# One block for the router and the experts, image by image

**Profile.** One profiled execution on the slowest core, in us unless ns is written; L12 is line 12 of the kernel. 1 busy time (PEld: TensorE's weight loads), 2 busy tenths in 40 slices (PEclk: granted clock), 3 DMA queues, 4 the chain that ended last, 5 costly groups with the idle time before them and its releaser, 6 DMA issues. The chain is left out here.

```text
span 2377.2 us, 35188 instructions
## 1 busy us (share of the span) xinstructions
PE 2077.1 (87%) x10756; PEld 1203.9 (51%) x10756; DVE 1574.3 (66%) x1957; ACT 1388.0 (58%) x2101; POOL 647.5 (27%) x795
## 2 busy tenths in 40 slices
PE   6479999977999996678999999999999985569998
PEld 2368888866888884323333333323323333545555
DVE  4767777766777775677778878776666534645655
ACT  4367777756777774235566666777776762224333
POOL 3222422432233233421232120000000002056666
PEclk9589999977999997579999999999999996589999
DMA  3000000000000000100000000000000001088885
GB/s 82 0 1 0 0 0 0 0 0 0 0 0 0 0 0 12 31 12 13 14 14 8 14 15 1 8 1 8 8 8 8 8 8 34 9 168 173 164 172 110
DMA packets 54477, 65.61 MB, mean 28 GB/s; under 512 B 20035, under 2 KB 30947, under 8 KB 54371
## 3 DMA queue, kind: packets, MB, share of 16 engines
q1 hardware_dynamic: 53651, 64.10, 13.2%
q10 hardware_dynamic: 720, 0.13, 0.0%
HBM read 52.10 MB, written 2.36 MB: 23 GB/s over the span
## 5 line engine op out<-in xcount | busy, mean ns | idle before, releaser
L1421 DVE TENSOR_REDUCE ca.peaks<-ca.pM 128x2 f32<-128x1024 f32 (+3 forms) x576 | 628.1, 1132 | 268.0 <-PE ca.pM L1152 151.6
L1317 ACT ACTIVATE ca.probs<-ca.pS 128x512 f32<-128x512 f32 (+3 forms) x1152 | 591.7, 559 | 291.9 <-PE ca.pS L1171 209.2
L1171 PE MATMUL ca.pS<-ca.QT,ca.KT 99*128 99x512 bf16 (+3 forms) x1152 | 424.8, 374 | 47.6 <-ACT ca.probs L1317 29.9
L1152 PE MATMUL ca.pM<-ca.KT,ca.QT 96*128 96x512 bf16 (+3 forms) x1152 | 383.6, 373 | 35.5 <-DVE ca.peaks L1421 25.4
L572 ACT ACTIVATE ga.attn<-ga.pS 128x1024 f32<-128x1024 f32 x256 | 263.5, 1029 | 160.2 <-PE ga.pS L497 143.4
L721 DVE TENSOR_TENSOR ga.attn_lo<-ga.attn,ga.attn_hi 128x1024 fp32r<-128x1024 f32 x256 | 313.9, 1226 | 35.5
L1171 PEld LDWEIGHTS ca.pS<-ca.QT,ca.KT 99*128 99x128 bf16 x1152 | 110.7, 98 | 359.3 <-ACT ca.probs L1317 306.2
L1191 PE MATMUL ca.pO<-ca.probs,ca.VA 128*32 128x512 f32 (+3 forms) x2304 | 290.6, 577 | 0.0
L574 ACT ACTIVATE ga.attn<-ga.attn 128x1024 f32<-128x1024 f32 x256 | 271.5, 1061 | 30.1
L717 DVE CAST ga.attn_hi<-ga.attn 128x1024 fp32r<-128x1024 f32 x256 | 180.0, 703 | 164.7 <-ACT ga.attn L574 164.7
L1370 POOL TENSOR_TENSOR ca.squares<-all.XC 128x256 f32<-128x256 f32 x16 | 9.8, 612 | 783.2 <-DVE all.XC L1459 783.2
(11 more groups left out here) (248 smaller groups left out, 2924.8 us busy)
## 6 DMA issues: line engine op xcount, KB each, us to landing
ex.wb<-wd SPq DMA_DIRECT2D x96, 160.0 KB
ex.wb<-wd SPq DMA_DIRECT2D x48, 256.0 KB
ex.wb<-wd SPq DMA_DIRECT2D x32, 224.0 KB
ex.wb<-wd SPq DMA_DIRECT2D x80, 64.0 KB
tok.x<-x SPq DMA_DIRECT2D x16, 256.0 KB, 8.2
ca.QT<-ca.QP SPq DMA_DIRECT2D x32, 96.0 KB, 2.3
ca.QT<-ca.QP SPq DMA_DIRECT2D x32, 64.0 KB, 2.1
out<-all.H SPq DMA_DIRECT2D x16, 128.0 KB, 5.7
```

The source lines that it names most:

```text
L1152: last = pe.matmul(pM[:, h, 0:keys], QT[0:STACK, n % 3, h, t * P:(t + 1) * P], KT[0:STACK, b, h // 2, c * CH:c * CH + keys], start=True, s ...
L1171: last = pe.matmul(pS[:, h % 2, q0:CH], KT[:, b, h // 2, (c * CT + t) * P:(c * CT + t + 1) * P], QT[:, n % 3, h, q0:CH], start=True, stop= ...
L1317: act.activation(probs[:, e % 2, hh, q0:CH], pS[:, hh % 2, q0:CH], ACT.Exp, scale=float(HD) ** -0.5).then_inc(probs_made, 1)
L1421: dve.tensor_reduce(peaks[:, t, 2 * k:2 * k + 2, c:c + 1].rearrange("p h c -> p (h c)"), pM[:, 2 * k:2 * k + 2, 0:keys], AX.X, ALU.max).th ...
```

**Old kernel.**

- median of 3 runs: 2373.42 us (2372.11 to 2380.23)
- the profiled execution: its own time: 2378.99 us
- its span: 2377.2 us
- mean granted TensorE clock: 0.921
- PE, DVE, ACT, POOL busy: 87%, 66%, 58%, 27%
- first routing operation, first expert scaling: 1992.83 us, 2097.37 us

**Reference program.**

```python
flat = _rmsnorm(x, ln2_w).reshape(-1, Cx)                 # 8192 x 64
probs = jax.nn.softmax(flat @ router_w.T, axis=-1)        # 8192 x 8
tp, ti = jax.lax.top_k(probs, TOPK)                       # TOPK = 2
tp = tp / (jnp.sum(tp, axis=-1, keepdims=True) + 1e-09)
weights = jnp.sum(tp[..., None] * jax.nn.one_hot(ti, NE, dtype=flat.dtype), axis=1)
out = jnp.zeros_like(flat)
for e in range(NE):                                       # NE = 8, hidden 170 each
    hh = jax.nn.silu(flat @ w1[e].T) * (flat @ w3[e].T)
    out = out + weights[:, e:e + 1] * (hh @ w2[e].T)
return x + out.reshape(Bx, Tx, Cx)
```

**Modification.**

`routing` keeps only the root of the mean square. All else moves into the block of `experts` and is done by image. Image 0 is turned and routed with one product against the router weights' two parts side by side (the halves are added on VectorE), ranked, and its weights stored, by SyncE and ScalarE; the transfers of chunk 0 are issued by both too. Image 1 is turned and routed behind it, through the banks of `pA` and `pB`, ahead of the first expert. ScalarE moves the turned rows to `fT` out of PSUM directly and takes the expert weights' high part, VectorE the low part; GpSimd has none of it. The raw weights and the chunk pairs lie in `hidden`. Image 1 is ranked in five pieces between the blocks 12 to 20 (of 176), its weights are turned two blocks later, and stored by SyncE ahead of the spread of chunk 8. `compare`, `count_gaps` and `choose` are the ranking of before, over the columns of one image. Removed lines are left out below.

```diff
+RANK_AT = (12, 14, 16, 18, 20)
...
+            dve.reciprocal(weight[:, :, 0], root[:])
...
+    PAIR_SLOTS = 4
+    TURN_SLOTS = 4
+    TG = BT // 16
...
+        raw1, raw3 = (hidden[:, k:k + 3, :].rearrange("p k n -> p (k n)")[:, 0:HIDDEN] for k in (0, 3))
+        pair = hidden[:, 6:6 + PAIR_SLOTS, :].rearrange("p s (t c) -> p s t c", c=2 * C)
...
+        turn_banks = [pA[:, 0, :], pA[:, 1, :], pB[:, 0, :], pB[:, 1, :]]
+        logit_banks = [pL, pY]
...
+        def store_weights(eng, b, first, end):
+
+            eng.wait_ge(wT_made, b + 1)
+            for e in range(first, end):
+                eng.dma_start(wd[e, b * SEQ:(b + 1) * SEQ].rearrange("(g t p) -> t g p", t=16, p=P),
+                              wT[e * 16:(e + 1) * 16, b, :, :]).then_inc(wd_stored[b], 16)
+
+        def spread(eng, n, some):
+
+            eng.wait_ge(wd_stored[n // CHUNKS], 16 * NE)
+            if n >= 2:
+                eng.wait_ge(part_made, (n - 1) * HM)
+            for k, e, first, end in some:
+                eng.dma_start(wb[first:end, n % 2, k, :],
+                              wd[e, n * CH:(n + 1) * CH].partition_broadcast(end - first)).then_inc(wb_in[n % 2], 16)
         @block.sync
         def _(sp):
             rows = out.rearrange("b (t p) c -> p (b t) c", p=P)
...
+            store_weights(sp, 0, 0, NE // 2)
+            spread(sp, 0, segments[:half])
+            spread(sp, 1, segments)
             for n in range(N):
                 if n + 2 < N:
+                    if n + 2 == CHUNKS:
+                        store_weights(sp, 1, 0, NE)
+                    spread(sp, n + 2, segments)
                 sp.wait_ge(out_made, n + 1)
                 sp.dma_start(rows[:, n * CT:(n + 1) * CT, :], H[:, n * CT:(n + 1) * CT, :]).then_inc(stored, 16)
             sp.wait_ge(stored, 16 * N)
...
+            def turn(n):
+                pe.wait_ge(pair_made, n + 1)
+                if n >= TURN_SLOTS:
+                    pe.wait_ge(fT_made, n + 1 - TURN_SLOTS)
+                for t in range(CT):
+                    last = pe.transpose(turn_banks[n % TURN_SLOTS][:, t * P:(t + 1) * P], pair[:, n % PAIR_SLOTS, t, :],
+                                        ident[:])
+                last.then_inc(rows_ready, 1)
+
+            def route(n):
+                b, c = divmod(n, CHUNKS)
+                pe.wait_ge(fT_made, n + 1)
+                for t in range(CT):
+                    tile = c * CT + t
+                    last = pe.matmul(logit_banks[b][:, tile * 2 * NE:(tile + 1) * 2 * NE],
+                                     fT[:, (n * CT + t) * P:(n * CT + t + 1) * P], rboth[:], start=True, stop=True)
+                last.then_inc(logits_ready, 1)
+
+            def turn_weights(b):
+                pe.wait_ge(turned_made, b + 1)
+                if b:
+                    pe.wait_ge(wT_made, b)
+                for g in range(TG):
+                    last = pe.transpose(pL[:, g * P:(g + 1) * P], turned[:, b, g, :, :].rearrange("p e t -> p (e t)"),
+                                        ident[:])
+                last.then_inc(wT_ready, 1)
+
             pe.wait_ge(ident_in, 16)
+            turn(0)
+            turn(1)
+            pe.wait_ge(router_made, 1)
+            for n in range(2, CHUNKS + 2):
+                if n < CHUNKS:
+                    turn(n)
+                route(n - 2)
+            turn_weights(0)
+            turn(CHUNKS)
+            turn(CHUNKS + 1)
+            for n in range(CHUNKS + 2, N + 2):
+                if n < N:
+                    turn(n)
+                route(n - 2)
+            pe.wait_ge(wlo_made, 2)
...
+                if k == 0:
+                    if n:
+                        pe.wait_ge(yT_made, n)
+                    else:
+                        pe.wait_ge(w2_made, 1)
+                        pe.wait_ge(logits_taken, BATCH)
                 for j in range(2):
...
             for g in range(ALL + LAG + 2):
                 if g < ALL:
                     project(g)
+                if g == RANK_AT[-1] + 2:
+                    turn_weights(1)
                 if LAG <= g < ALL + LAG:
                     n, k = divmod(g - LAG, HM)
...
+            act.wait_ge(warm_made, 1)
+            act.activation(warm[:, 1:2], warm[:, 0:1], ACT.Exp)
+
+            def take_rows(n):
+                act.wait_ge(rows_ready, n + 1)
+                act.activation(fT[:, n * CH:(n + 1) * CH], turn_banks[n % TURN_SLOTS], ACT.Copy).then_inc(fT_made, 1)
+
+            def exponentials(b):
+                act.wait_ge(margin_made, b + 1)
+                act.activation(prob[:], prob[:], ACT.Exp).then_inc(exp_made, 1)
+
+            def take_weights(b):
+                act.wait_ge(wT_ready, b + 1)
+                act.activation(wT[:, b, :, :].rearrange("p g t -> p (g t)"), pL[:, 0:TG * P], ACT.Copy).then_inc(wT_made, 1)
+
+            for n in range(CHUNKS):
+                take_rows(n)
+            exponentials(0)
+            act.wait_ge(expert_weights_in, 80)
+            act.wait_ge(router_in, 80)
+            for raw, hi in ((raw1, w1hi), (raw3, w3hi)):
+                act.activation(hi[:], raw, ACT.Copy, scale=ln2[:, 0:1]).then_inc(whi_made, 1)
+            take_weights(0)
+            store_weights(act, 0, NE // 2, NE)
+            for n in range(CHUNKS, N):
+                take_rows(n)
+                if n == CHUNKS + 2:
+                    spread(act, 0, segments[half:])
+            exponentials(1)
             def silu(g):
                 rows = blocks[g % HM][0]
...
                 if g < ALL:
                     silu(g)
+                if g == RANK_AT[-1] + 2:
+                    take_weights(1)
                 if g >= HM + LAG and (g - LAG - 1) % HM == HM - 1:
...
+            chain = Chain(dve, dve_chain)
+
+            def split(n):
+                tiles = slice(n * CT, (n + 1) * CT)
+                own = pair[:, n % PAIR_SLOTS, :, :]
+                if n >= PAIR_SLOTS:
+                    dve.wait_ge(rows_ready, n + 1 - PAIR_SLOTS)
+                chain.then(dve.tensor_tensor(flat[:, n % 2, :, :], X3[:, tiles, :], bcast(weight[:, tiles, 0], 2, C),
+                                             ALU.mult))
+                chain.ready()
+                chain.then(dve.tensor_copy(own[:, :, 0:C].bitcast(F32R), flat[:, n % 2, :, :]))
+                chain.ready()
+                dve.tensor_tensor(own[:, :, C:2 * C], flat[:, n % 2, :, :], own[:, :, 0:C],
+                                  ALU.subtract).then_inc(pair_made, 1)
+
+            def margin(b):
+                dve.wait_ge(logits_ready, (b + 1) * CHUNKS)
+                both = logit_banks[b][:].rearrange("p (t w e) -> p t w e", w=2, e=NE)
+                chain.then(dve.tensor_copy(halves[:], both[:, :, 0, :]))
+                chain.ready()
+                dve.tensor_tensor(logits[:], both[:, :, 1, :], halves[:], ALU.add).then_inc(logits_taken, 1)
+                dve.wait_ge(logits_taken, b + 1)
+                chain.then(dve.tensor_reduce(top[:], logits[:], AX.X, ALU.max))
+                chain.ready()
+                dve.tensor_tensor(prob[:], logits[:], bcast(top[:], 2, NE), ALU.subtract).then_inc(margin_made, 1)
+
+            def probabilities(b):
...
+
+            dve.memset(warm[:, 0:1], 0.0).then_inc(warm_made, 1)
+            split(0)
+            split(1)
+            split(2)
+            dve.wait_ge(router_in, 80)
+            chain.then(dve.tensor_scalar(rraw[:], rraw[:], ln2[:, 0:1], None, ALU.mult))
+            chain.ready()
+            chain.then(dve.tensor_copy(rboth[:, 0:NE], rraw[:]))
+            chain.ready()
+            dve.tensor_tensor(rboth[:, NE:2 * NE], rraw[:], rboth[:, 0:NE].bitcast(F32), ALU.subtract).then_inc(router_made, 1)
+            for n in range(3, CHUNKS):
+                split(n)
+            margin(0)
+            probabilities(0)
+            compare()
+            count_gaps(range(2, NE))
+            choose(0)
+            for n in range(CHUNKS, CHUNKS + 2):
+                split(n)
+            dve.wait_ge(expert_weights_in, 80)
+            for i, (raw, hi, lo) in enumerate(((raw1, w1hi, w1lo), (raw3, w3hi, w3lo))):
+                dve.wait_ge(whi_made, i + 1)
+                dve.scalar_tensor_tensor(out=lo[:], in0=raw, scalar=ln2[:, 0:1], in1=hi[:].bitcast(F32),
+                                         op0=ALU.mult, op1=ALU.subtract).then_inc(wlo_made, 1)
+            for n in range(CHUNKS + 2, N):
+                split(n)
             for k, (rows, e0, e1) in enumerate(blocks):
                 if e1 - e0 == 2:
                     s = int(starts[k])
                     last = dve.tensor_tensor(w2[:, s:s + C], w2[:, s:s + C], w2[:, s + C:s + 2 * C], ALU.add)
             last.then_inc(w2_made, 1)
+            margin(1)
...
+                if g == RANK_AT[0]:
+                    probabilities(1)
+                elif g == RANK_AT[1]:
+                    compare()
+                elif g == RANK_AT[2]:
```

(186 more changed lines are left out.)

18 lines of the change are left out of this document (4 added, 14 removed).

**Effect.** Change in run time: -1.0%.

The changed kernel took 2349.91 us (2347.85 to 2353.84, 4 runs) against 2376.60 us for the kernel before on the same chip: a ratio of 0.9895, 95% interval 0.9871 to 0.9920, so 27 us less. Run once more later, unaltered, beside other runs of the kernel before, it took 2342.78 us against 2374.25 us: 0.9860, interval 0.9833 to 0.9888, 31 us less.

A forecast was written before the change was run, and what follows sets the result against it. Up to the first expert scaling the kernel was taken to run one thing after another, and from the third chunk to be bounded by DMA. 2373.4 - 42 + 4 gave about 2336 us, range 2323 to 2352.

The forecast's parts named there:

- 4 us given back: At chunk 8, 4 us lost as image 1's stores queue behind chunk 7's transfers; nothing for image 1's ranking.
- The steps on that way: Routing to first scaling: eight chunks end near 2014.5, weights turned 2030, image 1's last product 2051, chunk 0's rows 2055.
- The step that failed: In chunk 1, image 1's ranking costs nothing, as TensorE has some 3 us of slack there.
- The term for the stores: At chunk 8, image 1's stores queue behind the transfers for chunk 7, costing 4 us.
- The strongest way to the other side: Clock staying 0.50 into the experts: five chunks cost over 10 us each, some 2386 us; slower by over 0.3%: 0.03.
- the price: In routing, a 0.4 us operation took 2.74 us beside GpSimd's weight split, which was counted as gone.

The follow-up runs named there:

- the second profile: The changed kernel run again unaltered, beside the kernel before on the same chip: 2342.78 us, ratio 0.9860.
- two variants with the same code up to there: Two edits of the changed kernel: image 1's weights turned six blocks later (2343.56 us), and image 1's stores issued by ScalarE instead of SyncE (2343.38 us).

**Why the prediction held for the time, and what it missed.**

The forecast was 2336 us, from a first expert scaling 42 us earlier and 4 us given back. The time fell by 27 us in one comparison and 31 in the other, to 2349.9 and 2342.8 us: inside the range of 2323 to 2352 us, the first by only 2 us, and less than forecast.

**The main cause of the gain** is the shorter way to the first scaling. From the first routing operation it took 104.5 us before and 59.1 and 60.1 us after in two profiles: 45 us less. Before, three things stood one behind the other: 58.5 us of routing both images, 17.9 us of ranking, and 28.2 us until the first expert weights were there. After, only image 0's eight chunks and half of the ranking stand ahead of the first store (at 2026.7 us), and the transfers of chunk 0 (2029.9 to 2051.4 us) run while image 1 is routed (until 2050.7 us). This is read off the timelines; no run takes the parts of the change apart, so what the loss of GpSimd's weight split or the second queue brought by itself is not shown.

**The steps on that way** came out close, in part by luck. Image 0's last router product was forecast at 2014.5 us and its logits were taken from 2013.07 us; the turned weights were forecast at 2030 and ready at 2025.5, as the ranking was sized too long. Two other numbers were too small: a chunk has 30 transfers, not 26, and an issue on ScalarE took 0.72 us, not 0.5, so ScalarE's 15 issues took 10.86 us, 4.4 us more than 13 at 0.5, and held TensorE for 6.73 us. The two errors cancelled, and image 1's last router product, forecast at 2051, was done by 2050.7. What ended the way was not what had been forecast. The weights of chunk 0 were to land last, at 2055; they landed at 2051.4, and the first scaling at 2052.67 waited for image 1's logits and 0.19 us for TensorE. In the second profile it waited 0.56 us for the weights instead: the two ways now end within about 1 us of each other.

**The step that failed** is that image 1's ranking would cost nothing, because TensorE has some 3 us of slack in chunk 1. TensorE had no such slack, and the work runs on VectorE. Chunk 1 in the kernel before (length; TensorE, its weight loads, VectorE, ScalarE, GpSimd; clock, DMA share, GB/s):

```profile
2111.90:2130.00 18.10, 17.78 (x80) 10.91 (x78) 10.14 (x17) 8.09 (x14) 11.86 (x9) 1.00 0.87 171
```

TensorE was busy for 17.78 of 18.1 us. VectorE had 8 us free, and a wait of 2.84 us for weights at the chunk's end. The ranking takes 10.2 us of VectorE with GpSimd idle, already more than that, and took 16.7 us beside GpSimd's products. 10.1 + 16.7 is 26.8 us, and chunk 1 took 26.0, with VectorE busy for 25.45 of them. Without that ranking chunk 1 took 18.6 us and chunk 2 17.4 instead of 20.0, the ratio to the kernel before was 0.9824 instead of 0.9860 and 0.9895, and 9 us up to the end of chunk 2 were gone. Chunk 2 was longer because the weights of chunk 3 go into chunk 1's buffer, and are issued only when chunk 1 is scaled: 0.1 us behind chunk 2's start and not 2.8 us ahead of it. They took 20 us in both kernels.

That the place is at fault and not the work was shown by moving it. In five pieces at the ends of chunks 0 to 4 it cost 0.8 us up to the end of chunk 2 and 1.7 us in chunks 3 to 6; ahead of the experts in one piece it cost 5 us. Turning the weights on TensorE six blocks later left chunk 1 at 26.0 us, so TensorE's wait was a symptom.

**The term for the stores** came out at about its size: 4 us were given for the stores of image 1 standing behind chunk 7's transfers. Chunk 7 took 20.9 and 21.7 us against 18.0 before, 3 to 4 us more, and with the stores issued by ScalarE it took 16.9 us.

**The rest of what was given back**: chunk 0 took about 2 us more (16.7 and 16.3 against 14.5), a term that the sum did not have. Before, the first four scalings stood back to back (2.70 us for four), since TensorE had filled its banks while waiting; now each waits for a product at half clock. With TensorE ahead again (image 1 ranked first) chunk 0 took 13.7 us. A full clock goes with a short chunk 0 too: in the profiles of two variants with the same code up to there it came back within 2 us of the first scaling and not after 6 to 7, and chunk 0 took 14.7 and 14.8 us. Why it came back earlier there is open. The sum over the first profile is 2.2 (chunk 0) + 7.9 (chunk 1) + 2.5 (chunk 2) + 4.0 (chunks 3 to 6) + 2.9 (chunk 7), 19.5 us; in the second profile the 4.0 us were 0.4, and they stay unexplained.

**The strongest way to the other side**, the clock staying at half into the experts, did not occur: it was 0.50 through the routing, 0.80 over chunk 0 and 1.00 by chunk 3, and after TensorE's wait for the ranking (5.15 us) it was 0.88 in chunk 2. That did not set the chunk's length: with the full clock over chunk 2, in the profile with the stores issued by ScalarE, it took 21.1 us.

**Contention**: beside a multiplying GpSimd an operation of VectorE with two inputs in SBUF took 1.13 to 1.43 us instead of 0.36. The prediction knew the price (0.4 us had become 2.74 us beside GpSimd's weight split in the kernel before) and counted it as gone, while moving the ranking beside GpSimd's other work. The ranking took 6.5 us more there (16.7 for 10.2), most of the 7.9 us by which chunk 1 grew; no run has it in chunk 1 without GpSimd's products beside it, so that share is an estimate. The Trainium skill ("SBUF — State Buffer", section "Who interferes with whom") says that a VectorE instruction with two SBUF inputs contends with a GpSimd instruction that reads SBUF, and that on trn2 `tensor_reduce` never does. The trace agrees on the first with these numbers; and on the second: a reduction that started at 2071.18, in the midst of GpSimd's products (2070.20 to 2073.06), took 0.40 us, as in image 0's ranking (0.42), and the `tensor_tensor` behind it 1.33 us for 0.42.

**What to carry to other kernels.**

Slack has to be counted on the engine that takes the moved work, in that stage, and beside the neighbours it will have there: VectorE was free on average in the experts, but 16.7 us of it do not fit into one chunk of 18. Work that is hidden in a pipeline belongs where its engine already waits, here at the chunk's edge, where it also ran at full speed (2.5 us in all, against 9 to 10 inside one chunk); and work that can only hide by stretching its stage may be cheaper ahead of it (5 us here). A stage that is stretched to its end costs the next one too, as the refill of its buffer starts late. A transfer added to an in-order queue costs the next one behind it its head start, so issue it early, or from a queue that has room.

**What the runs showed of the hardware that was not expected.**

- Fifteen transfers issued by ScalarE took 10.86 us (0.72 us each) while SyncE issued too, and ScalarE's next activation waited until they were out: TensorE idled 6.73 us for it. ScalarE's row and TensorE's behind it:

```profile
2033.13 10.86 ACTq L1651 DMA_DIRECT2D ex.wb<-wd  x15
```

```profile
2044.69 1.02 PE L1694 MATMUL ex.pY<-ex.rboth,moe.fT 128*128 128x16 f32 x4 [6.73 <-ACT moe.fT L1797]
```

  Single stores put between two activations took 0.31 to 0.34 us each. The Trainium skill ("DMA: Bandwidth & Descriptors", section "Issuing engines are not separate DMA queues") says that issuing from several engines only saves sequencer time, usually small beside the transfer. Here that time on the second sequencer was itself on the path.
- The same code ahead of the router reached it anywhere between 1982.0 and 1995.2 us in different profiles. That spread is larger than most of the effects studied here.
